# Attention score tiles for the row maxima: two heads in turn, each from 64 rows in one row half of TensorE

### Which function is being tuned?

```python
# B, S, E = 8, 512, 256; H, D = 16, 16; float32
def attention(x, ctx):                       # x = layernorm(input)
    q, k, v = heads(x @ Wq), heads(ctx @ Wk), heads(ctx @ Wv)
    scores = einsum("bhsd,bhkd->bhsk", q, k) + rel_bias[buckets]
    attn = softmax(scores)                   # over k
    return einsum("bhsk,bhkd->bshd", attn, v).reshape(B, S, E) @ Wo

x = x + attention(layernorm(x), ctx)
x = x + moe(layernorm(x))                    # 32 experts, 6 chosen for each token, and a shared expert
```

### What was edited?

From batch 1 on, the tiles for the maxima use 64 rows, the first four of the six terms. Heads with an even number read rows 0 to 63 of the stacks that are there already. Heads with an odd number are loaded a second time, into rows 64 to 127 of a ring of three buffers, eight transfers of 16 KB a head, 448 in all. The tiles of two neighbouring heads are numbered in turn; both of a pair are issued one after the other, at the place in the chunk where one was issued before, and the pair has one wait on the maxima, which leaves only the latest earlier tile unread. Batch 0 keeps 96 rows with the new order. The third ring buffer lies in `spare`, and a table read late (`seen`) moves into a buffer of the residual.

```diff
+RING = 3
+HALF = P // 2
+def score_tile(j):
+    return 2 * (j // (2 * TB)) + j % 2, j % (2 * TB) // 2
...
+            def load_odd(n, i):
+                at = (n - 1) * (H // 2) + i
+                slot, used = at % RING, at - RING
+                if used >= 0:
+                    sp.wait_ge(c["s"].sem, c["s"].value(used // (H // 2) + 1, 2 * TB * (used % (H // 2) + 1)))
+                for t_, terms in enumerate(TERMS[0:HALF // D]):
+                    for k in range(2):
+                        src = sc["parts"][n, k, (2 * i + 1) * D:(2 * i + 2) * D, terms[k], :]
+                        sp.dma_start(odd[slot][HALF + t_ * D:HALF + (t_ + 1) * D, k, :], src).then_inc(c["odd"][slot].sem, 16)
...
-                h_, qb = j // TB, j % TB
-                if j == 0 or j >= 3:
-                    t.wait_ge(c["mx"].sem, c["mx"].value(n, max(j - 2, 0)))
+                h_, qb = score_tile(j)
+                if j % 2 == 0:
+                    t.wait_ge(c["mx"].sem, c["mx"].value(n, max(j - 1, 0)))
...
-                t.matmul(sp_[j % 3][:, :], qs[0:KQ, n % 2, h_, qb * P:(qb + 1) * P], ks[0:KQ, n % 2, h_, :], start=True, stop=True).then_inc(c["s"].sem, 1)
+                at = slice(qb * P, (qb + 1) * P)
+                if n == 0:
+                    q, k = qs[0:KQ, 0, h_, at], ks[0:KQ, 0, h_, :]
+                elif h_ % 2 == 0:
+                    q, k = qs[0:HALF, n % 2, h_, at], ks[0:HALF, n % 2, h_, :]
+                else:
+                    i = (n - 1) * (H // 2) + h_ // 2
+                    q, k = odd[i % RING][HALF:P, 0, at], odd[i % RING][HALF:P, 1, :]
+                if n and j % (2 * TB) == 0:
+                    i = (n - 1) * (H // 2) + h_ // 2
+                    t.wait_ge(c["odd"][i % RING].sem, c["odd"][i % RING].value(i // RING))
+                t.matmul(sp_[j % 3][:, :], q, k, start=True, stop=True).then_inc(c["s"].sem, 1)
...
                     def one():
-                        if todo:
-                            ahead, j = todo.pop(0)
+                        for ahead, j in todo[0:2]:
                             scores(n + ahead, j)
+                        del todo[0:2]
```

More of the change, by code:

```diff
@@ L462, in attend_counts @@
         nm_out=[count(f"at_nm_out{i}", 16) for i in range(2)], nm_in=[count(f"at_nm_in{i}", 16) for i in range(2)],
+        odd=[count(f"at_odd{i}", 16 * 2 * HALF // D) for i in range(RING)],
         v_in=count("at_v_in", 16), v=count("at_v", H // 4), v_ones=sem("at_v_ones"),
@@ L477, in score_tiles @@
 def score_tiles(k, first):
-    if not first:
+    if not first or k >= CH // 2:
         return [(1, 2 * k), (1, 2 * k + 1)]
@@ L482, in score_tiles @@
         return [(0, NS - 4 * (CATCH_UP - k) + i) for i in range(4)]
-    if k < CH // 2:
-        return [(1, j) for j in range(*(NH2 * (k + i - CATCH_UP) // (CH // 2 - CATCH_UP) for i in range(2)))]
-    return [(1, 2 * k), (1, 2 * k + 1)]
+    return [(1, j) for j in range(*(2 * (NH2 // 2 * (k + i - CATCH_UP) // (CH // 2 - CATCH_UP)) for i in range(2)))]
+def score_tile(j):
+    return 2 * (j // (2 * TB)) + j % 2, j % (2 * TB) // 2
+RING = 3
+HALF = P // 2
 AT_MAX_BACK = CH // 2 + 2
@@ L572, in attend @@
         x1 = [sb(f"x1_{u}", [P, TB, E]) for u in range(2)]
+        odd = [sb(f"odd{i}", [P, 2, S], BF16) for i in range(RING - 1)]
+        odd.append(spare[:, 2 * TB * E:2 * TB * E + S].bitcast(BF16).rearrange("p (k s) -> p k s", k=2))
         nm, nmT = sb("nm", [P, NS]), sb("nmT", [NH2, 2, 3, P], BF16)
@@ L598, in attend @@
         num, start, tab_i = rt("num", [P, 2]), rt("start", [P, 2]), rt("tab_i", [P, 4, 2], I32)
-        seen, lane = rt("seen", [P, 2 * P], I32), rt("lane", [P, 1])
+        seen, lane = x1[0][:, 0, 0:2 * P].bitcast(I32), rt("lane", [P, 1])
         sp_ = [ps(f"s{i}", [P, S]) for i in range(3)]
@@ L644, in _ @@
             load_stacks(sp, sc, qs, ks, c["stack"], 1, 1, 0)
+            for i in range(RING):
+                load_odd(1, i)
             sp.dma_start(wo[:, :, :], a["wo"].rearrange("(c p) e -> p c e", p=P)).then_inc(c["once"], 16)
@@ L650, in _ @@
             for n in range(B):
+                if 1 <= n < B - 1:
+                    load_odd(n + 1, 2)
                 if n + 1 < B:
@@ L655, in _ @@
                 if n + 1 < B:
+                    load_odd(n + 1, 3)
                     sp.wait_ge(c["st"].sem, c["st"].value(n - 1))
@@ L659, in _ @@
                 residual(n)
+                if n + 1 < B:
+                    load_odd(n + 1, 4)
+                    load_odd(n + 1, 5)
                 if n >= 1:
@@ L671, in _ @@
                 if n + 1 < B:
+                    load_odd(n + 1, 6)
                     maxima(n + 1, 0)
+                    load_odd(n + 1, 7)
+                if n + 2 < B:
+                    load_odd(n + 2, 0)
+                    load_odd(n + 2, 1)
             sp.wait_ge(c["st"].sem, c["st"].value(B - 1))
@@ L686, in _ @@
             sp.dma_start(tiles[:, :, :], sc["tiletab"][0:3].rearrange("w p c -> (w p c)").rearrange("(o w i) -> o w i", o=1, w=3)).then_inc(r["tiles"], 16)
+            sp.wait_ge(c["x1_out"].sem, c["x1_out"].value(B - 2))
+            sp.wait_ge(r["xn"].sem, r["xn"].value(B - 2))
             sp.dma_start(seen[:, :], sc["tiletab"][3].rearrange("p c -> (p c)").rearrange("(o i) -> o i", o=1).to_broadcast([P, 2 * P])).then_inc(r["tiles"], 16)
@@ L698, in row_max @@
                     v.wait_ge(c["nmp"].sem, c["nmp"].value(n - 1, j // NH2 + 1))
-                v.reduce_max(nm[:, j:j + 1], sp_[j % 3][:, :], X, negate=True).then_inc(c["mx"].sem, 1)
+                h_, qb = score_tile(j)
+                v.reduce_max(nm[:, h_ * TB + qb:h_ * TB + qb + 1], sp_[j % 3][:, :], X, negate=True).then_inc(c["mx"].sem, 1)
             def split_max(n, i):
```

### What does the profiler show before the change?

One profiled execution on the slowest core, in us unless ns is written; L12 is line 12 of the kernel. 1 busy time (PEld: TensorE's weight loads), 2 busy tenths in 40 slices (PEclk: granted clock), 3 DMA queues, 4 the chain that ended last, 5 costly groups with the idle time before them and its releaser, 6 DMA issues. The chain is left out here.

```text
span 1248.3 us, 23817 instructions
## 1 busy us (share of the span) xinstructions
PE 1127.3 (90%) x5707; PEld 661.2 (53%) x5708; DVE 798.8 (64%) x2062; ACT 595.3 (48%) x1471; POOL 656.2 (53%) x681
## 2 busy tenths in 40 slices
PE   4689579999999999999997999699999999999876
PEld 1345313344444343434443465488888888888632
DVE  4366388878889898989852444255555555555766
ACT  0245315667676767666766232244444444444300
POOL 0001013535388888888888676255555555555500
PEclk9989858999999999999999999899999999999989
DMA  6967998866577777676321873385555555555798
GB/s 151 160 236 261 268 125 128 95 87 101 87 138 161 148 146 158 134 169 134 125 103 70 340 298 119 107 317 170 169 172 163 168 165 165 174 166 168 270 360 347
DMA packets 121507, 219.21 MB, mean 176 GB/s; under 512 B 19721, under 2 KB 95200, under 8 KB 118260
## 3 DMA queue, kind: packets, MB, share of 16 engines
q1 hardware_dynamic: 97244, 157.49, 52.4%
q0 software_dynamic: 19968, 56.67, 12.6%
q10 hardware_dynamic: 4224, 4.19, 1.0%
HBM read 126.90 MB, written 95.56 MB: 178 GB/s over the span
## 5 line engine op out<-in xcount | busy, mean ns | idle before, releaser
L699 DVE TENSOR_REDUCE at_nm<-at_s 128x1 f32<-128x512 f32 x512 | 325.4, 681 | 74.7 <-PE at_s L1141 70.8
L950 ACT ACTIVATE at_pr<-at_st 128x512 f32<-128x512 f32 x512 | 283.5, 598 | 138.8 <-PE at_st L1155 115.7
L1479 POOL DMA_INDIRECT y<-ex_y,ex_wi x224 | 220.3, 983 | 182.3 <-issue 111.4
L1060 POOL TENSOR_TENSOR at_pr<-at_pr,weights 128x436 f32<-128x436 f32 (+1 forms) x192 | 214.3, 1121 | 111.7 <-ACT at_pr L950 109.4
L1572 PE MATMUL ex_up<-weights,ex_xT 128*128 x896 | 234.8, 385 | 5.2 <-issue 5.2
L1141 PE MATMUL at_s<-weights 96*128 96x512 bf16 x512 | 204.8, 405 | 30.9 <-PEq L243 14.7
L1080 POOL DMA_INDIRECT slots<-rt_rows,rt_slots x192 | 189.5, 987 | 57.6 <-issue 44.9
L1155 PE MATMUL at_st<-weights 111*128 111x512 bf16 x512 | 193.1, 385 | 1.1 <-ACT at_pr L950 0.7
L1572 PEld LDWEIGHTS ex_up<-weights,ex_xT 128*128 128x128 f32 x896 | 167.3, 191 | 40.9 <-issue 19.5
L1500 ACT ACTIVATE ex_sg<-ex_up 128x128 f32<-128x128 f32 x224 | 62.1, 277 | 209.3 <-PE ex_up L1572 209.3
L1175 PE MATMUL at_o<-at_pr,at_vt 128*32 128x512 f32 x1024 | 137.2, 608 | 10.0 <-POOL at_pr L1060 10.0
(11 more groups left out here) (175 smaller groups left out, 1252.4 us busy)
## 6 DMA issues: line engine op xcount, KB each, us to landing
ex_x<-slots SPq DMA_DIRECT2D x224, 160.0 KB, 2.3
weights<-parts SPq DMA_DIRECT2D x192, 128.0 KB
weights<-y SPq DMA_DIRECT2D x16, 1536.0 KB, 13.2
parts<-pr_parts SPq DMA_DIRECT2D x8, 1536.0 KB, 5.6
weights<-in_experts SPq DMA_DIRECT2D x8, 1536.0 KB, 22.0
slots<-rt_padrow SPq DMA_DIRECT2D x33, 160.0 KB, 2.7
pr_x<-in_x SPq DMA_DIRECT2D x8, 512.0 KB, 8.1
pr_cT<-in_ctxT SPq DMA_DIRECT2D x8, 512.0 KB, 8.2
```

Of the source, the lines that this page charges most:

```text
L699: v.reduce_max(nm[:, j:j + 1], sp_[j % 3][:, :], X, negate=True).then_inc(c["mx"].sem, 1)
L950: s.activation(pr[k % 4][:, j, :], st_[m % 3][:, :], ACT.Exp).then_inc(c["ex"].sem, 1)
L1060: g_.tensor_tensor(pr[k % 4][:, :, lo:hi], pr[k % 4][:, :, lo:hi], near[:, h_:h_ + 2, at:at + hi - lo], ALU.mult).then_inc(c["mul"].sem, 1)
L1479: g.indirect_dma_start(sc["y"], bass.IndirectOffsetOnAxis(ap=wi[u][:, 1:2].bitcast(U32), axis=0), y[u % YR][:, :], None, bounds_check=NY - ...
```

### How fast was the old version?

| quantity | before |
|---|---|
| median of 3 runs | 1248.26 us (1248.09 to 1249.98) |
| the profiled execution's own time | 1250.36 us |
| its span | 1248.3 us |
| TensorE (PE) busy | 1127.3 us, 90% |
| VectorE (DVE) busy | 798.8 us, 64% |
| GpSimd (POOL) busy | 656.2 us, 53% |
| ScalarE (ACT) busy | 595.3 us, 48% |
| score products for the maxima (L1141) | 512, 204.8 us |
| row maxima (L699) | 512, 325.4 us |
| DMA: packets, MB | 121507, 219.21 |

### What was predicted before the run?

TensorE was taken to set attention's pace, Vector and GpSimd close behind. Of at most 49 us saved, half was counted, 26 us, with nothing charged for loads: 1222 us, range 1205 to 1245.

### What happened to the run time?

New time over old: 1.0368, so slower.

The change makes the kernel slower: 1294.2 us (1291.64 to 1299.53) against 1248.86 us (1248.09 to 1249.98), a ratio of 1.0368 with the 95% interval 1.0332 to 1.0404. That is 45 us more. (The kernel before has one run more here than in its table, which moves its median from 1248.26 us.)

A forecast was written before the change was run, and what follows sets the result against it.

The forecast's parts named there:

- the halves overlap: Score products in attention: two row halves issued back to back overlap as value products in column strips do, saving about 0.22 us a chunk.
- the added loads cost nothing: Second loads of odd heads: 448 of 16 KB, placed chunks ahead, charged nothing.
- The expected gain: TensorE in attention: at most 49 us over 224 chunks, half counted, about 3.7 us a batch, 26 us.
- a chunk loses about 0.22 us of TensorE: Attention chunks scored from halves: overlap takes about 0.22 us of TensorE from each, 49 us at most over 224.
- The limits from VectorE and GpSimd: Attention, per batch: Vector needs 55 us and GpSimd 57, nearly level with TensorE's 56 after losing 7 us.
- A discount of about half: Attention: half the saving arrives, 26 of at most 49 us, with three engines nearly level and Vector holding less stored work.
- The pairwise wait on the maxima: Score tiles: a pair waits for all but one earlier maxima, leaving Vector less stored work while the values run.
- The case named for the other side: Attention: halves do not overlap or loads arrive late, costing about 1 us a batch, 1255 us; slower given 0.12.

### Why was the prediction wrong?

The prediction was 1222 us, 1205 to 1245, by two steps: the halves overlap and free 0.22 us of TensorE a chunk, of which half arrives, and the added loads cost nothing. Both failed.

**The main cause of the loss is that the second loads of the odd heads come late, and TensorE waits for them.** The step that failed is the added loads' cost: the prediction placed them chunks ahead and charged them nothing. With the ring filled once and never again, and all products, orders and waits on maxima left in, the kernel took 1251.4 us instead of 1294.2: the loads account for 43 of the 45 us. They are not dear as traffic: with the same 448 transfers made, but into buffers that nobody reads, it took 1256.6 us. TensorE's trace after the change has eleven long waits for a ring buffer, 35.0 us in all, and after the longest of them stretches at a lower clock, such as 0.59 for 4 us. What separates loads read from loads unread, 38 us, is this waiting and what follows from it. In the two profiled executions, which have the same products, TensorE was idle 28.1 us longer (161.1 against 133.0) and busy 7.1 us longer (1129.3 against 1122.2); the second is what a lower clock would do, but no run takes the clock apart from the waits.

**They are late because of what stands ahead of them.** Each batch sends 24 stack loads of 128 KB through the same queue, and the head that TensorE needed at 438.1 us had been issued at 422.8 to 426.6, behind twelve of these and the residual. Without the stack loads from batch 2 on, every wait for the ring after the first batch vanished and the kernel took 1259.0 us, with the ring and its eight issues a head unchanged. A buffer that comes free is needed again after the two other heads of the ring, eight chunks later, which is an estimate of some 16 us (63 us a batch of 32 chunks). SyncE's 5.9 us for issuing the stack loads, 3.7 us for the head itself and some 11.5 us until TensorE had it are more than that. The page "DMA: Bandwidth & Descriptors" of the Trainium skill (section "Queues, rings and completion order") says that on each DMA engine descriptors are consumed in ring order. The trace agrees: 24 KB of row maxima took 10.8 us from issue to the end of the wait for them behind the stacks (445.8 to 456.6), and 1.6 us (481.9 to 483.5) with no stack load issued in the 40 us before.

**The expected gain is absent for another reason.** The prediction took the overlap from the value products, of which TensorE runs several in different column strips at once, and that part holds: two halves started at the same time, and with overlap the kernel was 30 us faster (1251.4, with the ring filled once) than with both heads in the lower half (1281.5). What it left out is the passage between full and half rows, at which its step "a chunk loses about 0.22 us of TensorE" failed. A product followed another after 0.22 us as long as both had 96 or 111 rows, and after 0.32 us when 64 rows came next to 111. Each chunk has two such passages, so 0.2 us is lost where 0.22 is won: 0.64 us from full-row product to full-row product, against 0.66 for two 96-row tiles in a pair. The passages alone, 64 rows in the lower half against 96 rows in the same pairs, cost 26.6 us of the kernel's time.

The trace shows where the 0.1 us lie. In the kernel before, the load of a stationary operand (PEld) runs while the product ahead is under way: that of the score tile at 400.29 started at 400.07. In the changed kernel the loads of the pair, and of the full-row product after it, are listed only at the start of their own products, 427.14 and 427.46. They take 0.09 to 0.10 us, which is what a passage costs; that the load is the whole of it is a reading of these rows and was not tested apart. The kernel before had such a passage already, into the value products: the first of them, 128 rows in a column strip, started at 401.03 together with its load, 0.31 us after the score tile at 400.72. So a hint of the price stood in the trace that the overlap was read from. Before, then after:

```profile
400.07 0.10 PEld L1141 LDWEIGHTS at_s<-weights 96*128 96x128 bf16 x1
...
400.29 0.10 PEld L1155 LDWEIGHTS at_st<-weights 111*128 111x128 bf16 x1
...
400.72 0.38 PE L1141 MATMUL at_s<-weights 96*128 96x512 bf16 x1
401.03 0.16 PEld L1175 LDWEIGHTS at_o<-at_pr,at_vt 128*32 128x32 f32 x8 [0.43 <-issue]
```

```profile
427.14 0.09 PEld L1188 LDWEIGHTS at_s<-weights 64*128 64x128 bf16 x1 [0.23 <-DVE at_nm L735]
427.14 0.09 PEld L1188 LDWEIGHTS at_s<-at_odd 64*128 64x128 bf16 x1
...
427.46 0.10 PEld L1202 LDWEIGHTS at_st<-weights 111*128 111x128 bf16 x1 [0.23 <-issue]
```

The page "TensorEngine Tiling (Array Packing)" of the Trainium skill, under Key Properties, says that a change of tiling mode drains TensorE. The trace fits that, with about 0.1 us a passage here; whether TensorE drained it doesn't show.

**The limits from VectorE and GpSimd** (55 and 57 us a batch), by which half of the gain was taken off, were never reached, since TensorE got no shorter. A discount of about half was near all the same: the overlap brought 30 us where 0.22 us x 224 pairs make 49, and the passages cost 26.6 us where 0.2 us x 224 make 45; why some six tenths arrive no run shows. (Half of the 7 us a batch is 3.5 and not the 3.7 of the sum, which makes 25 us and not 26.) The pairwise wait on the maxima was rightly named as a loss but is small: with only the new order and the pairwise wait, and 96 rows for every tile, the kernel took 1254.9 us against 1249.5.

**The case named for the other side**, a kernel slower by late loads or halves that don't overlap, put both and the pairwise waits at 1 us a batch. The loads cost 43 us over the seven batches, 6 us each. The step from "placed chunks ahead" to "in time" would have needed the queue of the kernel before: a residual load of 0.5 MB issued behind the stacks took a median of 11.6 us to land in 330 to 490 us there, as the view of DMA issues says, and 24 KB of row maxima, issued at 417.74 behind twelve stack loads, were waited for until 426.52:

```profile
410.38 5.74 SPq L519 DMA_DIRECT2D weights<-parts  x12
417.74 0.31 SPq L621 DMA_DIRECT2D negmax<-at_nmT  x1
426.52 0.26 SPq L624 DMA_DIRECT2D weights<-negmax  x1
```

### What carries over to other kernels?

Before packing two small products into halves of the array, count the changes between full and half rows around them: a single pair between full-row products paid 0.1 us going in and 0.1 coming out, about as much as the overlap gave. Longer runs of half-row products, which would share one passage in and one out, were not tried. A load that a tight engine waits for is as late as the whole queue ahead of it, so its lead is to be measured from what stands before it in the queue and not from its own size; here the last 16 KB of a head, issued behind 2 MB, reached TensorE some 11.5 us later.

### What did the runs show of the hardware?

- A product of 64 rows next to one of 111 rows cost 0.32 us from start to start where 96 next to 111 cost 0.22, even when both heads used the lower rows and nothing overlapped. Next to 96 or 111 rows the stationary operand's load ran during the product ahead; between 64 and 111 rows it is listed at the start of its own product.
- Two products in different row halves started at the same time (427.14 us) and the next full-row product started 0.32 us later; with both in the lower half, one behind the other, that took 0.54 us.
- After a wait of 3.40 us, in a stretch of 4 us with 0.60 us of work, the granted clock of TensorE stood at 0.59 over the next 4 us, though the engine was then busy throughout. After waits of 1.70, 2.24 and 2.33 us it stood at 1.00.
